# Routing of a mixture-of-experts layer moved from a stage of its own into the attention loop before it

### What is the reference?

```python
x = x + xattn(layernorm(x), ctx)            # 16 heads of 16, bias by relative position, output times Wo
xf = layernorm(x).reshape(4096, 256)
scores = sigmoid(xf @ gate_weight.T)        # 32 experts in 8 groups of 4
sfc = scores + e_score_correction_bias
# best 4 groups by their largest sfc, then the best 6 experts within them
tw = scores at the chosen; tw = tw / tw.sum(-1) * 2.5
for e in range(32):
    routed += combine[:, e] * ((silu(xf @ gate_e.T) * (xf @ up_e.T)) @ down_e.T)
shared = (silu(xf @ sg.T) * (xf @ su.T)) @ sd.T
x = x + routed + shared
```

### What was edited?

Route is gone as a stage. Its work is interleaved by chunk number into the attention loop: in step n, the second normalisation, the logits, the choice and half the shared expert of batch n-1, and the counting, the other half of the shared expert and the scatters of batch n-2; two more steps, n = 8 and 9, run after the last attention batch. All of routing uses one PSUM bank, taken from the transposed scores, which keep two. Each token's row is kept once, as 256 values and 32 pairs (weight, place in y) by expert, and sent from there to its six places; ScalarE's copies go. The silu is made from a tanh. x1 stays in SBUF. The expert weights lie where the attention's operands were and are loaded behind the last attention batch. The experts pick their pair by a register on VectorE; y is ordered so that combine reads one contiguous piece for each partition. The loops over batches are written out.

```diff
-ROWW = E + 4
+ROWW = E + 2 * NE
...
+RT_STATS, RT_RSTD, RT_XN, RT_XT, RT_LG, RT_CHOOSE, RT_COUNT, RT_SCATTER = 12, 13, 14, (15, 16), 18, 20, 0, 8
+
+def shared_at(n, k):
+    for b in (n - 1, n - 2):
+        if 0 <= b < B:
+            begins = {(B + 1, 2 + 6 * t): t for t in range(TB)} if b == B - 1 else \
+                {(b + 1, 20): 0, (b + 1, 26): 1, (b + 2, 2): 2, (b + 2, 8): 3}
+            if (n, k) in begins:
+                return b, begins[n, k]
+    return None
...
-        st_ = [ps(f"st{i}", [P, S]) for i in range(3)]
+        st_ = [ps(f"st{i}", [P, S]) for i in range(2)]
...
+        z = ps("z", [P, S])
...
+            sp.wait_ge(c["st"].sem, c["st"].value(B - 1))
+            sp.wait_ge(c["mul"].sem, c["mul"].value(B - 1))
+            for i in range(B):
+                part = slice(i * (NE // B * WE), (i + 1) * (NE // B * WE))
+                sp.dma_start(weights[:, part], a["experts"][:, part]).then_inc(weights_in, 16)
...
         @block.vector
...
+                    if b1 is not None:
+                        if k == AT_O_LAST + 1:
+                            divide(b1, 3)
+                        if k in (AT_WO0, AT_WO1):
+                            add_residual(b1, (AT_WO0, AT_WO1).index(k))
+                        if k == RT_STATS:
+                            stats(b1)
+                        if k == RT_XN:
+                            normalise(b1)
+                        if RT_CHOOSE <= k < RT_CHOOSE + 10:
+                            choosing(b1, 2 if k < RT_CHOOSE + 9 else 1)
+                    if b2 is not None and k in (RT_COUNT + 1, RT_COUNT + 2, RT_COUNT + 3):
+                        choosing(b2, 2 if k < RT_COUNT + 3 else 4)
...
+                    up, down = shared_at(n, k - 1), shared_at(n, k - 5)
+                    if up:
+                        gate_hidden(*up)
+                    if down:
+                        add_shared(*down)
...
         @block.gpsimd
...
+            def scatter(b, i):
+                t, j = i // TOPK, i % TOPK
+                if i == 0:
+                    g_.wait_ge(r["r"].sem, r["r"].value(b))
+                    stand_alone(g_, passed)
+                g_.indirect_dma_start(sc["slots"], bass.IndirectOffsetOnAxis(ap=slots[b % 2][:, t, j:j + 1], axis=0),
+                                      rows[b % 2][:, t, :], None).then_inc(r["scat"][b % 2].sem, 16)
...
+            for n in range(B + 2):
+                b1, b2 = batches(n)
+                for k in range(CH):
+                    if n < B:
+                        near_bias(n, k)
+                    if b1 is not None and k == RT_RSTD:
+                        norm(b1)
+                    if b2 is not None and k >= RT_SCATTER:
+                        scatter(b2, k - RT_SCATTER)
...
         @block.tensor
...
-                    if m == 0 or m >= 3:
-                        t.wait_ge(c["ex"].sem, c["ex"].value(n, max(m - 2, 0)))
-                    t.matmul(st_[m % 3][:, :], ks[0:KS, odd, h, kb * P:(kb + 1) * P], qs[0:KS, odd, h, :],
+                    t.wait_ge(c["ex"].sem, c["ex"].value(n, m - 1))
+                    t.matmul(st_[m % 2][:, :], ks[0:KS, n % 2, h_, kb * P:(kb + 1) * P], qs[0:KS, n % 2, h_, :],
...
+            def shared_up(b, q, i):
+                if i == 0:
+                    if q == (0 if b == B - 1 else 2):
+                        t.wait_ge(r["r"].sem, r["r"].value(b, R_COUNTED))
+                    elif q == 0:
+                        t.wait_ge(r["ex"].sem, r["ex"].value(b))
+                    else:
+                        t.wait_ge(r["base"].sem, r["base"].value(b, q))
+                mm = t.matmul(z[:, :], xT[:, i, q * P:(q + 1) * P], wsh[:, i, :], start=(i == 0), stop=(i == EC - 1))
+                if i == EC - 1:
+                    mm.then_inc(r["up"].sem, 1)
...
+                        if k in RT_XT:
+                            rows_back(b1, RT_XT.index(k))
+                        if k == RT_LG:
+                            logits(b1)
+                    if b2 is not None and k == RT_COUNT:
+                        count(b2)
...
+            def choice(n, u, at, used):
+                column = entry(v, 2, n, 2 * (NE - 1))
+                v.wait_ge(step("x_in", u).sem, at("x_in", u))
+                if used:
+                    v.wait_ge(step("y_out", u).sem, at("y_out", u - U))
+                v.tensor_copy(wi[u][:, :], x[u][:, bass.ds(column + E, 2)]).then_inc(step("wi", u).sem, 1)
...
-        y_rows = sc["y"].rearrange("(n t p j) e -> n p t (j e)", t=TB, j=TOPK, p=P)
+        y_rows = sc["y"].rearrange("(n p t j) e -> n p t (j e)", t=TB, j=TOPK, p=P)
```

More of the change, by code:

```diff
@@ L113, in build @@
             identb = held.enter_context(nc.sbuf_tensor("identb", [P, P], BF16))
[L114 to L124, removed]
+            tiles = held.enter_context(nc.sbuf_tensor("tiles", [1, 3, 2 * P], I32))
+            weights = held.enter_context(nc.sbuf_tensor("weights", [P, NE * WE], F32))
+            near = weights[:, 0:H * NEAR_W].rearrange("p (h w) -> p h w", h=H)
+            qs, ks = (weights[:, H * NEAR_W + i * H * S:H * NEAR_W + (i + 1) * H * S].bitcast(BF16)
+                      .rearrange("p (u h s) -> p u h s", u=2, h=H) for i in range(2))
+            project(nc, a, sc, counts, sem, c1, c2, passed, ident, identb, near, qs, ks)
+            attend(nc, a, sc, c2, c3, passed, ident, identb, near, qs, ks, tiles, weights, c4["weights"])
+            with nc.sbuf_tensor("acc", [P, B, TB, E], F32) as acc:
                 experts(nc, a, sc, c4, passed, ident, tiles, weights, acc, c5["acc_in"])
-            combine(nc, a, sc, c5, passed, acc, out)
+                combine(nc, a, sc, c5, passed, acc, weights, out)
 class Tables:
@@ L498, in near_range, with route_counts, attend @@
     return max(lo, 0), min(hi, S), max(lo, 0) - lo
-def attend(nc, a, sc, c, passed, ident, identb, near, qs, ks, acc, acc_in):
+def route_counts(count, sem):
+    return dict(
+        once=sem("rt_once"), init=sem("rt_init"), end=sem("rt_end"), pads=sem("rt_pads"), padrow=sem("rt_padrow"),
+        tab=sem("rt_tab"), tiles=sem("rt_tiles"), dummy=sem("rt_dummy"), base_out=count("rt_base_out", 16),
+        scat=[count(f"rt_scat{u}", 16 * TB * TOPK, 0) for u in range(2)],
+        stats=count("rt_stats", 8), rstd=count("rt_rstd", 2), xn=count("rt_xn", TB), tp=count("rt_tp", 2),
+        xT=count("rt_xT", 2), lg=count("rt_lg"), ex=count("rt_ex"), r=count("rt_r", R_STEPS),
+        cnt=count("rt_cnt"), up=count("rt_up", TB), silu=count("rt_silu", TB), h=count("rt_h", 2 * TB),
+        ht=count("rt_ht", TB), hT=count("rt_hT", TB), dn=count("rt_dn", TB), base=count("rt_base", TB),
+    )
+R_SELECTED = 22
+R_CHOSEN = 29
+R_COUNTED = 31
+R_STEPS = 37
+T_LAST = 16
+def attend(nc, a, sc, c, r, passed, ident, identb, near, qs, ks, tiles, weights, weights_in):
     with ExitStack() as es:
@@ L526, in _, with pad @@
+        def pad(eng, experts):
+            with eng.Fori(experts.start // 4, experts.stop // 4) as e4:
+                for e in range(4):
+                    at = eng.value_load(padidx[0:1, bass.ds(e4 * 4 + e, 1)], min_val=0, max_val=PADS - P)
+                    eng.dma_start(sc["slots"][bass.ds(at, P), :], padrow[:, :]).then_inc(r["pads"], 16)
         @block.sync
         def _(sp):
-            def stacks(n, odd, half):
-                load_stacks(sp, sc, qs, ks, c["stack"], n, odd, half)
@@ L546, in residual @@
             def residual(n):
[L547 to L551, removed]
+                sp.wait_ge(r["base_out"].sem, r["base_out"].value(n - 2))
+                sp.dma_start(x1[n % 2][:, :, :], x_rows[n]).then_inc(c["res"].sem, 16)
+            sp.dma_start(wo[:, :, :], a["wo"].rearrange("(c p) e -> p c e", p=P)).then_inc(c["once"], 16)
@@ new lines, in _ @@
+            values_in(0)
+            load_stacks(sp, sc, qs, ks, c["stack"], 0, 0, 1)
+            maxima(0, 0)
+            load_stacks(sp, sc, qs, ks, c["stack"], 1, 1, 0)
+            for dst_, src in ((gate, a["gateT"].rearrange("(c p) e -> p c e", p=P)), (wsh, a["shared"]), (wsd, a["shared_dn"]),
+                              (ebias, a["ebias"].to_broadcast([P, NE])), (earlier, a["earlier"].rearrange("p (i j) -> p i j", j=NG)),
+                              (regions, a["regions"]), (before32, a["before"])):
+                sp.dma_start(dst_[tuple(slice(None) for _ in dst_.shape)], src).then_inc(r["once"], 16)
@@ L552, in batch @@
+            for n in range(B):
+                if n + 1 < B:
                     sp.wait_ge(c["v"].sem, c["v"].value(n))
                     values_in(n + 1)
-                maxima(n, odd, 1)
-                if not last:
+                maxima(n, 1)
+                if n + 1 < B:
                     sp.wait_ge(c["st"].sem, c["st"].value(n - 1))
-                    stacks(n + 1, 1 - odd, 1)
-                if not first:
-                    store(n - 1)
+                    load_stacks(sp, sc, qs, ks, c["stack"], n + 1, (n + 1) % 2, 1)
```

(164 more changed lines are left out.)

698 lines of the change are left out of this document (245 added, 453 removed).

### Where does the old version spend its time?

How to read it: one execution, slowest core, us unless ns; L and a number is a source line. 1 busy time by engine, 2 the same in 40 slices (tenths; PEclk the granted TensorE clock), 3 DMA queues, 4 the chain that set the end, 5 groups by cost and what they waited for, 6 DMA issues and landing times. The chain is left out here.

```text
span 1416.3 us, 24450 instructions
## 1 busy us (share of the span) xinstructions
PE 1116.8 (79%) x5291; PEld 642.4 (45%) x5292; DVE 824.6 (58%) x1920; ACT 628.9 (44%) x1512; POOL 772.7 (55%) x770
## 2 busy tenths in 40 slices
PE   5599579999999999974867677339999999999400
PEld 1355112333333333323534344228888878888300
DVE  4465489888888888405765554214444444444297
ACT  1345027676776776762443343014444444444200
POOL 0010026666666666761777777725555555555386
PEclk9799569999999999995786776769999999999755
DMA  6878969549449455014455544948544454454297
GB/s 143 171 258 301 162 88 107 91 64 121 70 69 132 63 75 92 2 60 146 167 200 190 183 176 178 273 113 286 153 149 147 149 154 146 150 150 138 104 419 308
DMA packets 126685, 217.61 MB, mean 154 GB/s; under 512 B 19929, under 2 KB 95280, under 8 KB 125508
## 3 DMA queue, kind: packets, MB, share of 16 engines
q1 hardware_dynamic: 100716, 160.48, 47.6%
q0 software_dynamic: 19968, 50.77, 9.9%
q10 hardware_dynamic: 5952, 5.79, 1.3%
HBM read 128.31 MB, written 92.84 MB: 156 GB/s over the span
## 5 line engine op out<-in xcount | busy, mean ns | idle before, releaser
L723 POOL TENSOR_TENSOR at_pr<-at_pr,near 128x436 f32<-128x436 f32 (+1 forms) x256 | 285.1, 1118 | 182.3 <-ACT at_pr L664 178.7
L594 DVE TENSOR_REDUCE at_nm<-at_s 128x1 f32<-128x512 f32 x512 | 321.0, 683 | 58.9 <-PE at_s L741 55.9
L664 ACT ACTIVATE at_pr<-at_st 128x512 f32<-128x512 f32 x512 | 271.8, 598 | 113.6 <-PE at_st L755 113.0
L1416 POOL DMA_INDIRECT y<-ex_y,ex_x x224 | 220.5, 984 | 182.1 <-issue 111.5
L1495 PE MATMUL ex_up<-weights,ex_xT 128*128 x896 | 235.0, 385 | 5.2 <-issue 5.2
L1029 POOL DMA_INDIRECT slots<-rt_rows,rt_slots x192 | 187.9, 978 | 75.5 <-issue 73.7
L741 PE MATMUL at_s<-ks,qs 96*128 96x512 bf16 x512 | 204.5, 405 | 30.5 <-PEq L229 16.4
L755 PE MATMUL at_st<-qs,ks 111*128 111x512 bf16 x512 | 192.0, 385 | 6.4 <-ACT at_pr L664 6.3
L1495 PEld LDWEIGHTS ex_up<-weights,ex_xT 128*128 128x128 f32 x896 | 167.6, 191 | 40.8 <-issue 19.6
L1459 DVE TENSOR_TENSOR ex_h<-ex_sg,ex_up 128x128 f32<-128x128 f32 x224 | 64.4, 288 | 205.7 <-ACT ex_sg L1437 203.0
L1437 ACT ACTIVATE ex_sg<-ex_up 128x128 f32<-128x128 f32 x224 | 62.2, 278 | 210.8 <-PE ex_up L1495 210.8
(11 more groups left out here) (159 smaller groups left out, 1280.8 us busy)
## 6 DMA issues: line engine op xcount, KB each, us to landing
ex_x<-slots SPq DMA_DIRECT2D x224, 130.0 KB, 2.1
yy<-y SPq DMA_DIRECT2D x8, 2304.0 KB, 23.3
parts<-pr_parts SPq DMA_DIRECT2D x8, 1536.0 KB, 5.7
qs<-parts SPq DMA_DIRECT2D x96, 128.0 KB, 7.2
ks<-parts SPq DMA_DIRECT2D x96, 128.0 KB, 7.8
weights<-in_experts SPq DMA_DIRECT2D x8, 1536.0 KB, 8.3
acc<-x SPq DMA_DIRECT2D x16, 512.0 KB, 4.2
yy<-y SPq DMA_DIRECT2D x8, 768.0 KB, 25.1
```

What stands on the lines that cost most here:

```text
L594: v.reduce_max(nm[:, j:j + 1], sp_[j % 3][:, :], X, negate=True).then_inc(c["mx"].sem, 1)
L664: s.activation(pr[k % 4][:, j, :], st_[m % 3][:, :], ACT.Exp).then_inc(c["ex"].sem, 1)
L723: g_.tensor_tensor(pr[k % 4][:, :, lo:hi], pr[k % 4][:, :, lo:hi], near[:, h:h + 2, at:at + hi - lo], ALU.mult).then_inc(c["mul"].sem, 1)
L1416: g.indirect_dma_start(sc["y"], bass.IndirectOffsetOnAxis(ap=x[u][:, E + 1:E + 2].bitcast(U32), axis=0), y[u % YR][:, :], None, bounds_che ...
```

### What were the times without the change?

| what | us |
|---|---|
| measured, median of three | 1417.58 |
| span of the profiled execution | 1416.3 |
| TensorE (PE) busy | 1116.8 (79%) |
| VectorE (DVE) busy | 824.6 (58%) |
| ScalarE (ACT) busy | 628.9 (44%) |
| GpSimd (POOL) busy | 772.7 (55%) |
| window 420 to 520 us (attend): PE, DVE, ACT, POOL busy of 100 | 97.1, 83.3, 70.2, 64.4 |
| window 700 to 840 us (route): PE, DVE, ACT, POOL busy of 140 | 98.9, 80.1, 54.3, 107.8 |
| granted TensorE clock in these two windows, share of full speed | 1.00, 0.76 |
| row maximum of a score tile on DVE, mean of 512 | 0.683 |
| a load of an eighth of the expert weights (1.5 MB), issue to landing, median | 8.3 |

### What did the forecast say?

Routing spread over the TensorE-bound attention loop, GpSimd then tightest: the loop grows 170 to 180 us, about 75 us follow, so experts begin near 885 instead of 950 us. Predicted 1345 us, between 1285 and 1400.

### What happened to the run time?

Slower: a run takes 0.8% more time than it did.

The kernel with the change took 1431.46 us (median of four runs, 1426.84 to 1432.6), before it 1418.9 us beside it; the ratio is 1.008, with a 95% interval of 1.0051 to 1.0109. It is slower by 0.8%; 1345 us had been forecast. The profiled execution spans 1425.0 us.

A forecast was written before the change was run, and what follows sets the result against it.

The forecast's parts named there:

- Bound by TensorE: Attention loop before the change: TensorE sets the pace at 55 us a batch and its matmuls hardly wait.
- 15 to 18 us a batch of added routing matmuls: Attention loop: TensorE gains the shared expert, transposes and logits, estimated at 15 to 18 us a batch.
- GpSimd as the tightest engine: Attention loop: 24 scatters at 2.5 us behind products, plus eight chunks at TensorE's pace, make about 80 us a batch.
- VectorE's part: Attention loop: VectorE, 47 us busy a batch, gains nearly 20 us.
- The sum for the loop: Attention loop grows some 25 us in each of five batches, 15 in the second, 30 in the last: 170 to 180.
- The end behind the loop: After the loop: two last scatter rounds, 24 times 1.37 us each, with 12.6 MB of expert weights beside them: about 75 us.
- The strongest way to the other side: Loop and tail: three nearly full engines coupled by small rings stall, 92 us a batch, exposed tail, 1430 us; slower had 0.08.

### Why was the prediction wrong?

The forecast was 1345 us, faster; the kernel is slower by 0.8% (1431.46 against 1418.9 us). The main cause: the attention loop grew by 216 us and the stretch behind it shrank by only 208 us. In the loop a batch grew by 33.9 us. Of these, 15.3 vanish when GpSimd's products are cut to 8 of their columns (most of the bias left out): where products and scatters ran back to back on GpSimd, many of VectorE's casts, scalar and two-input operations in SBUF took two to seven times as long, and TensorE waited for them (10.4 us a batch more) and then ran at a lower clock (5.1 us). The smaller cause lies behind the loop: ScalarE issued 16 pad transfers ahead of a copy that the last batch needed, which cost 17 us.

- Bound by TensorE, and 15 to 18 us a batch of added routing matmuls: right. With the near products cut to 8 columns and everything else in place TensorE's busy time was 69.0 us a batch, 15.7 more than the 53.3 before, and a batch took 73.4 us, 18.6 more than the 54.8 before.
- GpSimd as the tightest engine, whose own time sets 80 us a batch: wrong, and the step that failed first. A batch took 88.7 us while GpSimd was busy 61.4 of them and waited for ScalarE's exponentials for 22.9. Its price was not its own time but what it did to VectorE. With products and scatters back to back, a row normalisation took 1188 ns, with short products 440; VectorE was busy 293.3 us in four batches, with short products 243.3 for as many instructions. TensorE's waits for VectorE made 58.0 us of the four batches, with short products 16.6. With the scatters alone taken out of the loop, a batch took 81.0 us, and with the products short as well 73.1.
- VectorE's part was in the forecast only as "nearly 20 us" of added work, for which it names no row and on which GpSimd has no effect. That term was mis-sized: VectorE's busy time a batch rose by 27.4 us, from 45.9 to 73.3, and with short products by 14.9. The trace of before gave a hint, a cast of 32 columns at 295 ns that takes 176 with GpSimd nearly idle, but it has no stretch in which products and scatters run back to back beside so much VectorE work.
- A fall of the clock in the loop was not counted. In the steady loop it was granted at 0.93 of full speed on average, between the levels of 2.4 and 1.2 GHz: in the 4 us from 455.5 us, TensorE was busy for 0.94 us, and in the next 4 us the clock was at 0.57. With short products, where TensorE's longest wait was 1.2 us, it stayed at 1.00, and the same matmuls took 20.3 us less busy time in four batches.
- The sum for the loop, 170 to 180 us: it measured 216. Five batches grew by 32 to 35 us instead of 25, which is nearly all of the difference.
- The end behind the loop, two rounds of scatters with the weights beside them, about 75 us: from the last residual add to the first weighing it was 97.8 us (861.8 to 959.6), and from the last near product to the first load 104.6. The weights were not it: all eight loads were issued by 849 us, and the slowest took 36.0 us. What was missed is the order of ScalarE's program, which had its pads and the tile table ahead of the shared expert's copy; the copy waited 28.7 us. With the pads in four groups behind the copies the 104.6 us became 87.6 and the whole 1414.89 us, 0.9958 of before. A smaller part is that from the issue of the last scatter to the first load 12 us pass, before the change and with the pads spread, which the forecast did not count. The forecast's own terms also add up to 889 to 899 us for the start of the experts, not to 885.
- The strongest way to the other side, three engines near full and coupled by small rings that stall each other at 92 us a batch, with an exposed tail, 1430 us: engines that stall each other did come, and both figures are near. But the rings that it blamed are not the cause, since they are the same where a batch takes 73.4 us, and the pads that made part of the tail were not in it. That 1430 us is so close to 1431.46 is partly luck.

That VectorE is held by a lock on a memory port is the account of the Trainium skill, and not a measurement. "SBUF — State Buffer", section "Who interferes with whom", has VectorE and GpSimd share a pair of ports; a VectorE operation in a mode that uses both of its ports, which copies, casts and tensor_scalar can enter, and a GpSimd instruction shut each other out for the whole of the one that came first. The trace agrees where it can: normalisations (tensor_scalar) and casts in SBUF grew, and row maxima, which read PSUM, kept 682 ns; in which mode an operation ran no row shows. The same section has an operation with two SBUF inputs collide with GpSimd instructions that read SBUF, not with ones that only write. The scaling of the weights, with two such inputs, took 281 ns with GpSimd nearly idle, 282 with scatters and short products, 878 with products alone and 1069 with both. That fits if the scatters only write, which no run shows; and a cast of 128 columns went the same way (217, 215, 1158, 1371 ns), so these runs do not tell the two kinds of operation apart. No run here takes the port away by itself, so the lock as the reason is the skill's; the hold by GpSimd's instructions is measured.

Left open: how much of the 18.6 us a batch could be hidden, how fast the kernel would be with the hold removed and the products whole, and what the 12 us behind the last scatter consist of. Moving only the normalisations to ScalarE gave 10 us (1421.07 us), and the hold moved to other operations.

### What carries over to other kernels?

Before filling an engine's idle time, ask which other engine it can hold up. Here VectorE's new operations beside GpSimd's products that were already there cost 7.9 us a batch, and filling GpSimd's gaps with scatters cost 7.7 more, though scatters beside short products cost 0.3. Durations taken from a stage in which the neighbours are quiet can be far too low in a merged one (434 ns read, 1188 measured). And when a stage is folded into another, read each engine's program order at its end: transfers that only the next stage needs must not stand ahead of a copy on the path that ends last.

### What did the runs show of the hardware that was not expected?

- The hold does not follow GpSimd's busy time. GpSimd was busy 65% of the attention loop before and 69% after. It was busy 148.2 us in four batches with products alone and 130.2 us with scatters and short products, and a batch took 81.0 and 73.4 us; with both whole, 245.6 us busy, it took 88.7, and with neither, 33.9 us busy, 73.1.
- It does not reach every VectorE operation in SBUF. Beside products and scatters a normalisation took 1188 ns, against 405 with GpSimd nearly idle, and a cast of 128 columns 1371 against 217; reciprocals (953 and 954), row statistics (410 and 410) and a sum over 128x256 (420 and 420) did not change.
- It does not go away with one operation. With the four normalisations moved to ScalarE, VectorE's busy time in four batches fell only from 293.3 to 285.8 us, since the casts and some comparisons grew.
- After the last scatter's issue 12 us pass before the next stage's first load (928.6 to 940.4 us before, 924.0 to 936.0 with the pads spread), and in the last 7 of them no transfer runs.
